# Weight splits in every second step, remainders of turned rows behind fewer sums, and the first attention operands split ahead of the last rotated heads

## The edit

It makes four changes. First, the weight blocks alternate between two buffers (the second is the space that later holds the queries), each is loaded a block earlier, and the splits stand in steps 0, 2, 4 and 6 of a block, the last two for the block after next; the remainder of a part stands two steps behind its high part. Second, the remainder of turned group g is subtracted behind the first min(g + 1, 4) sums of group g + 1, not behind all four, and for the first group TensorE runs the eight products with the high part of the rows before it waits for the remainder. Third, the first half of the first queries and the first two keys are split by ScalarE in the last two rotated steps, the first key's remainder stands directly behind the last rotary sum, and TensorE's first scores no longer wait for the last copied-out heads. Fourth, the first sequence's mask is made by VectorE, not by GpSimd. The loads of the new values of the first two sequences and of the second sequence's new queries and keys move behind the last store.

```diff
+        rope_blk = [wblk, v1_blk]
...
-            def load_block(n, split=None):
+            def load_block(n, split=None, buf=0):
                 if split is not None:
                     sp.wait_ge(wsplit_done, split)
-                sp.dma_start(wblk, wqkv[n, :, :, :] if isinstance(n, int) else
-                             wqkv[bass.ds(n, 1), :, :, :].rearrange("o p k n -> (o p) k n")).then_inc(wblk_in, DMA)
+                sp.dma_start(rope_blk[buf], wqkv[n, :, :, :] if isinstance(n, int) else
+                             wqkv[bass.ds(n, 1), :, :, :].rearrange("o p k n -> (o p) k n")).then_inc(blk_in[buf], DMA)
...
             load_block(NV_BLK, KC)
+            load_block(NV_BLK + 1, NV_BLK * KC, 1)
...
-            load_block(NV_BLK + 1, (NV_BLK + 1) * KC)
+            load_block(NV_BLK + 2, (NV_BLK + 1) * KC)
...
-                    if load and g == KC:
-                        load_block(n + (NV_BLK + 2), n * KC + (NV_BLK + 2) * KC)
+                    if load is not None and g == KC:
+                        load_block(n + (NV_BLK + 3), n * KC + (NV_BLK + 2) * KC, load)
...
                     if new and g == 2:
 
                         sp.wait_ge(rstored[0], (n * (G // 2) + 1) * DMA)
-                        for slot_new in range(2):
-                            sp.wait_ge(vstored[slot_new], NV_BLK * G // 2 * DMA)
-                        for slot_new in range(2):
-                            load_new(slot_new, slot_new)
-                            load_new_values(slot_new, slot_new)
-
-            with sp.Fori(0, ROPE_BLK - 5) as n:
-                store_rope(n, load=True)
+                        load_new(0, 0)
+                if new:
+                    load_new(1, 1)
+                    for s in range(2):
+                        sp.wait_ge(vstored[s], NV_BLK * G // 2 * DMA)
+                    for s in range(2):
+                        load_new_values(s, s)
+
+            store_rope(0, load=1)
+            with sp.Fori(0, (ROPE_BLK - 6) // 2) as h:
+                store_rope(h * 2 + 1, load=0)
+                store_rope(h * 2 + 2, load=1)
             for n in range(ROPE_BLK - 5, ROPE_BLK - 1):
                 slot, half = divmod(n - (ROPE_BLK - 5), 2)
-                store_rope(n, n + 2 < ROPE_BLK, (slot, half * NPP // 2, (half + 1) * NPP // 2))
+                store_rope(n, (n + 1) % 2 if n + 3 < ROPE_BLK else None, (slot, half * NPP // 2, (half + 1) * NPP // 2))
             store_rope(ROPE_BLK - 1, new=True)
...
             query_low(0, 0)
-            make_mask(0, 0)
             make_mask(1, 1)
             query_low(1, 1)
...
-            def rope_block(n, other, first=False, final=False):
+            def query_high(slot, half, landed=None):
+                if landed is not None:
+                    act.wait_ge(q_in[slot], landed)
+                part_of = slice(half * NQ_BLK // 2, (half + 1) * NQ_BLK // 2)
+                nc.scalar.activation(query_hi[slot][:, part_of, :], q_sb[slot][:, part_of, :], ACT.Copy).then_inc(query_hi_done, 1)
+
...
+            def rope_block(n, other, landed, first=False, final=False):
 
                 for g in range(G):
                     t = n * G + g
                     if g < G - 1 or not final:
                         root(t + 1, (g + 1) % 2)
+                    if final and g == G - 2:
+                        query_high(0, 0, DMA)
+                        key_high(0, 0, K_DMA, first=True)
+                    if final and g == G - 1:
+                        key_high(1, 1, first=True)
                     if g >= 1 or not first:
                         rope_out(t - 1, (g - 1) % 2, None if first and g < 3 else n * (G // 2) + (g - 1) // 2)
                     if g < G - 3 or not final:
                         square(t + 3, g + 3)
-                    if g < KC and not final:
-                        split_hi(g, other, (wblk_in, n * DMA + 3 * DMA) if g == 0 else None)
-
+                    if g in (0, 2) and not final:
+                        split_hi(g // 2 + 2, other, None, rope_blk[other])
+                    if g in (4, 6) and landed is not None:
+                        split_hi(g // 2 - 2, 1 - other, (blk_in[1 - other], landed) if g == 4 else None, rope_blk[1 - other])
+
+            for k in range(2):
+                split_hi(k, 1, (v1_in, 2 * DMA) if k == 0 else None, v1_blk)
             for t in range(2):
                 square(t, t, first=True)
             root(0, 0)
             square(2, 2)
-            rope_block(0, 1, first=True)
-            with act.Fori(0, (ROPE_BLK - 2) // 2) as h:
-                rope_block(h * 2 + 1, 0)
-                rope_block(h * 2 + 2, 1)
-            rope_block(ROPE_BLK - 1, 0, final=True)
+            rope_block(0, 1, 3 * DMA, first=True)
+            with act.Fori(0, NQ_BLK // 2 - 1) as h:
+                rope_block(h * 2 + 1, 0, h * DMA + 3 * DMA)
+                rope_block(h * 2 + 2, 1, h * DMA + 4 * DMA)
+            for n in range(NQ_BLK - 1, ROPE_BLK):
+                rope_block(n, (n + 1) % 2, (n // 2 + 3) * DMA if n + 2 < ROPE_BLK else None, final=n + 1 == ROPE_BLK)
             rope_out(ROPE_BLK * G - 1, 1, ROPE_BLK * G // 2 - 1)
...
             act.wait_ge(pad_zero, 2)
-            query_high(0, 0, DMA)
-            key_high(0, 0, K_DMA, first=True)
             query_high(0, 1)
-            key_high(1, 1, first=True)
             key_high(2, 2, first=True)
             key_high(3, 3, first=True)
             exponential(0, 0, 0)
...
             def project(s, slot, g, done):
 
                 group = slice(g * P, (g + 1) * P)
+                if done is vproj_done and s == 0 and g == 0:
+                    pe.wait_ge(xhi_done, 1)
+                    for k in range(KC):
+                        mm(bank(s), x_hi[:, k, group], w_hi[slot][:, k, :], start=k == 0, stop=False)
+                        mm(bank(s), x_hi[:, k, group], w_lo[slot][:, k, :], start=False, stop=False)
+                    pe.wait_ge(x1t_ready, 1)
+                    for k in range(KC):
+                        last = mm(bank(s), x_lo[:, k, group], w_hi[slot][:, k, :], start=False, stop=k == KC - 1)
+                    last.then_inc(done, 1)
+                    return
                 for k in range(KC):
                     mm(bank(s), x_hi[:, k, group], w_hi[slot][:, k, :], start=k == 0, stop=False)
                     mm(bank(s), x_hi[:, k, group], w_lo[slot][:, k, :], start=False, stop=False)
@@ -1115,7 +1139,7 @@
                         pe.wait_ge(wsplit_done, (n + 1) * KC)
                     else:
                         pe.wait_ge(vstage_ready, t - 1)
-                    if n == 0:
+                    if n == 0 and g >= 1:
                         pe.wait_ge(x1t_ready, g + 1)
                     project(n, n, g, vproj_done)
                     if n == 0 and g + 1 < G:
@@ -1216,9 +1240,11 @@
                 if i >= 1:
                     values(i - 1)
 
-            pe.wait_ge(rstage_ready, ROPE_BLK * G)
+            pe.wait_ge(qn_done, ROPE_BLK * G)
             pe.wait_ge(query_lo_done, 1)
             for n in range(2):
+                if n == 1:
+                    pe.wait_ge(rstage_ready, ROPE_BLK * G)
                 pe.wait_ge(key_lo_done, n + 1)
                 scores(n, 0, n)
             for i in range(G * STEPS):
@@ -1586,11 +1612,12 @@
                 dve.wait_ge(acc_done, G + n if k else g + 1)
                 nc.vector.scalar_tensor_tensor(acc[:, g, :], rows_sb[:, n % RROWS, :], weight_k[:, g, k:k + 1], acc[:, g, :],
                                                ALU.mult, ALU.add).then_inc(acc_done, 1)
-                if k == TOPK - 1 and g >= 1:
+                if k == min(g, TOPK) - 1:
                     x_low(g - 1)
             x_low(G - 1)
             for k in range(KC):
                 split_lo(NV_BLK, k, 0)
+            split_lo(NV_BLK + 1, 0, 1, v1_blk)
 
 
             heads = lambda a, slot: a[:, slot, :].rearrange("p (j d) -> p j d", j=REP)
@@ -1616,7 +1643,7 @@
                 dve.wait_ge(rs_done, t + 1)
                 nc.vector.tensor_tensor(rc[:, slot, :], rc[:, slot, :], rs[:, slot, :], ALU.add).then_inc(rope_done, 1)
 
-            def rope_block(n, other, tab, first=False, final=False):
+            def rope_block(n, other, tab, first=False, last=False, final=False):
 
                 for g in range(G):
                     t = n * G + g
@@ -1624,8 +1651,10 @@
                     if g >= 1 or not first:
                         rotate_sum(t - 1, (g - 1) % 2)
                     rotate_first(t, g, tab, first and g < 2)
-                    if 1 <= g <= KC and not final:
-                        split_lo(n + (NV_BLK + 1), g - 1, other)
+                    if g in (0, 2, 4) and not final:
+                        split_lo(n + (NV_BLK + 1), g // 2 + 1, other, rope_blk[other])
+                    if g == G - 2 and not last:
+                        split_lo(n + (NV_BLK + 2), 0, 1 - other, rope_blk[1 - other])
 
```

(44 more changed lines are left out.)

## The computation

```python
x = x + ffn0(cond0(x))            # top 4 of 16 experts per row, summed with weights
...
q = jnp.einsum('bsd,ed->bse', x, Wq).reshape(bsz, seqlen, HQ, D)   # 32 heads of 128
k = jnp.einsum('bsd,ed->bse', x, Wk).reshape(bsz, seqlen, HK, D)   # 8 heads
v = jnp.einsum('bsd,ed->bse', x, Wv).reshape(bsz, seqlen, HK, D)
q = _rmsnorm(q, q_norm_w)
k = _rmsnorm(k, k_norm_w)
q = _rope(q, pos)                 # t * cos plus swapped halves * sin
k = _rope(k, pos)
kc = k_cache[block_table]; vc = v_cache[block_table]               # 512 cached keys
scores = jnp.einsum('bqhd,bkhd->bhqk', q, k_all) * SCALE
scores = jnp.where(valid, scores, -1e30)
o = jnp.einsum('bhqk,bkhd->bqhd', jax.nn.softmax(scores), v_all)
```

## Baseline

| | |
|---|---|
| time, median of 3 runs | 1605.63 us (1598.41 to 1605.64) |
| time of the profiled execution | 1596.78 us |
| span of the profiled execution | 1594.3 us |
| TensorE busy | 1493.5 us (94%) |
| VectorE busy | 1185.0 us (74%) |
| ScalarE busy | 919.9 us (58%) |
| GpSimd busy | 586.0 us (37%) |
| DMA | 326.74 MB, 205 GB/s on average |

### Profiler output for the unedited kernel

One profiled execution on the slowest core, in us unless ns is written; L12 is line 12 of the kernel. 1 busy time (PEld: TensorE's weight loads), 2 busy tenths in 40 slices (PEclk: granted clock), 3 DMA queues, 4 the chain that ended last, 5 costly groups with the idle time before them and its releaser, 6 DMA issues.

```text
span 1594.3 us, 33021 instructions
## 1 busy us (share of the span) xinstructions
PE 1493.5 (94%) x9230; PEld 1268.2 (80%) x9231; DVE 1185.0 (74%) x2269; ACT 919.9 (58%) x2618; POOL 586.0 (37%) x537
## 2 busy tenths in 40 slices
PE   4999999995999999988999999999999999899898
PEld 3556666664777777767999999999999999788686
DVE  2667767776378888886888888888888888455663
ACT  2225556561366565556778787878787877223241
POOL 3012222215256666673444444444444442000200
PEclk9999999997999999997999999999999999999999
DMA  6414666326643436553888898888898895577531
GB/s 204 158 53 165 214 212 234 129 93 199 203 127 100 127 116 201 167 159 111 258 271 299 273 294 288 285 278 282 284 291 285 286 320 185 180 258 248 189 118 53
DMA packets 222402, 326.74 MB, mean 205 GB/s; under 512 B 22483, under 2 KB 162291, under 8 KB 218436
## 3 DMA queue, kind: packets, MB, share of 16 engines
q1 hardware_dynamic: 178196, 208.86, 41.0%
q0 software_dynamic: 24528, 84.78, 16.4%
q10 hardware_dynamic: 19552, 31.60, 5.4%
HBM read 266.57 MB, written 58.59 MB: 204 GB/s over the span
## 4 chain that ended last, share of the span: by engine, by line
PE 80%; DVE 5%; issue 4%; ACT 4%; DMA 4%; SPq 2%; POOL 1%; ACTq 1%; DVEq 0%; POOLq 0%
PE ps L1191 13%; PE ps L1177 7%; PE ps L1007 5%; PE ps L1105 4%; PE ps L1107 4%; PE ps L1106 4%; PE ps L1166 4%; PE ps L1164 4%; PE ps L1165 4%; PE ps L1193 3%; PE ps L1231 3%; PE ps L1232 3%; PE ps L1233 3%; PE ps L1031 3%; PE ps L1033 2%
## 5 line engine op out<-in xcount | busy, mean ns | idle before, releaser
L1191 PE MATMUL ps<-stage,cache 128*128 128x128 f32 x2048 | 270.3, 275 | 0.6 <-DVE ot_sb L1675 0.5
L1191 PEld LDWEIGHTS ps<-stage,cache 128*128 128x128 f32 x2048 | 250.9, 192 | 1.1 <-issue 1.0
L610 POOL DMA_INDIRECT cache<-in_v_pages,value_rows x120 | 134.7, 1123 | 232.4 <-PE ps L1193 203.1
L1661 DVE TENSOR_TENSOR key_lo<-cache,key_hi 128x544 fp32r<-128x544 f32 x256 | 203.0, 794 | 3.4 <-ACT key_hi L848 3.4
L822 ACT ACTIVATE p_all<-p_all,negmax 128x544 f32<-128x544 f32 x256 | 187.5, 733 | 3.3 <-DVE negmax L1647 3.3
L1647 DVE CUSTOM_DVE_ANT_0 p_all<-ps,mask_all 128x544 f32<-128x544 f32 x256 | 183.1, 716 | 3.5 <-POOL mask_all L629 2.1
L832 ACT ACTIVATE stage<-ps 128x256 f32<-128x256 f32 x256 | 98.4, 385 | 130.2 <-PE ps L1178 123.3
L1164 PE MATMUL ps<-key_hi,query_hi 128*128 128x288 f32 (+1 forms) x512 | 169.6, 331 | 3.3 <-DVE key_lo L1661 3.3
L1105 PE MATMUL ps<-w_hi,x_hi 128*128 128x512 f32 x384 | 158.7, 413 | 6.2 <-DVE x_lo L1578 5.2
L848 ACT ACTIVATE key_hi<-cache 128x544 fp32r<-128x544 f32 x256 | 163.7, 640 | 0.9 <-DMA cache<-in_k_pages 0.9
L1177 PE MATMUL ps<-ident,p_all 128*128 128x128 f32 x1024 | 155.4, 275 | 6.0 <-ACT p_all L822 6.0
(11 more groups left out here) (240 smaller groups left out, 3574.0 us busy)
## 6 DMA issues: line engine op xcount, KB each, us to landing
cache<-in_k_pages SPq DMA_DIRECT2D x512, 128.0 KB
cache<-in_experts SPq DMA_DIRECT2D x16, 1536.0 KB, 7.4
rope_dram<-stage SPq DMA_DIRECT2D x80, 256.0 KB, 2.5
q_all<-rope_dram SPq DMA_DIRECT2D x32, 512.0 KB, 4.0
arena<-o_dram SPq DMA_DIRECT2D x30, 448.0 KB, 3.9
arena<-inverse_dram SPq DMA_DIRECT2D x30, 448.0 KB, 4.8
routed_dram<-arena ACTq DMA_DIRECT2D x47, 256.0 KB, 2.0
wstage<-in_wqkv SPq DMA_DIRECT2D x11, 1024.0 KB, 5.6
```

The costliest lines, as they stand in the source:

```text
L1191: mm(bank(6)[:, 0:P], v_sb[slot][:, c, hk * D:(hk + 1) * D], pt_sb[n % 2][:, c * P:(c + 1) * P], start=c == 0, stop=False)
L1661: nc.vector.tensor_tensor(key_lo[:, slot, :, keys], k_sb[slot][:, :, keys], key_hi[n % RING][:, :].rearrange("p (c k) -> p c k", k=PSIZE), ...
```

## Measured

New time over old: 0.9925, so faster.

The changed kernel takes 1590.13 us (median of 5 runs, 1587.96 to 1596.35), the kernel before 1603.17 us beside it (median of 5, 1598.41 to 1605.64): a ratio of 0.9925, with a 95% interval of 0.9905 to 0.9946. The forecast was 1591 us. The profiled execution took 1589.01 us, its span is 1587.2 us.

The account below looks back on a forecast made before the run. TensorE was taken to bound the kernel, so the change only fills its holes: 5 + 4 + 4.5 = 13.5 us off 1605.63 us gives about 1592 us; predicted 1591 us, between 1580 and 1600 us.

Parts of the forecast that it names:

- Rotated steps: Steps around the rotary sums: 5 us of TensorE's 21.3 us of waits removed, a pair of steps taking about 6.9 us.
- Value projections: Start of the value projections: first remainder three sums earlier ends TensorE's 5.2 us wait, leaving about 4 us gain.
- First attention step: From last copy out to first masked maximum: early query and key splits and VectorE's mask gain about 4.5 us.
- The way to the other side: Rotated steps: split delays cost each of 36 pairs 0.4 us, 14 us, ending near 1606 us; within 0.5% 0.18, slower 0.05.

## Review

### Why the prediction was right

It forecast 1591 us from three independent gains, 5 + 4 + 4.5 = 13.5 us. The changed kernel took 1590.13 us against 1603.17, ratio 0.9925 (0.9905 to 0.9946), which is 12.0 us. Each gain was timed by making that part alone. That the forecast lies within 1 us of the measured time is partly luck: the parts alone add up to 10.6 us, all three terms came out smaller than forecast, and the sum was taken off 1605.63 us, 2.5 us more than the kernel before took beside the changed one.

- **Main cause.** The gain is spread over three places where TensorE stood idle. Alone, the weight splits in every second step gave 4.8 us (ratio 0.9970, interval 0.9953 to 0.9987), the new start of attention 3.4 us (0.9979, 0.9963 to 0.9995) and the earlier first remainder 2.4 us (0.9985, 0.9972 to 0.9998). Their product, 0.9934, is the whole effect within its interval.
- **Rotated steps: 5 us were forecast, 4.8 measured in time and 4.5 in the trace.** From the first rotary sum to the last it takes 268.97 us and not 273.49, and TensorE's idle time in this stretch fell from 20.1 to 15.7 us. The prediction said that the work of the splits stays on two paths and that a pair of steps would take about 6.9 us, not the 6.4 us of two free steps (steps without a split). The pair takes 6.89 us, a block of eight steps 27.65 us where it took 28.07. Spreading four splits over eight steps therefore kept most of the loss: free steps of 3.19 us would make a block of 25.5 us.
- **Why so little came from spreading the splits.** In one step of a pair VectorE runs without idle time, with a remainder of 1.23 us in it, and takes 3.70 us. In the next it waits 0.5 to 0.6 us for a root that stands on ScalarE behind a 0.65 us split. ScalarE's chain, the one with that split, holds the pair at 6.89 us. With ScalarE's split moved behind the next copy out, into idle time, a block fell to 26.6 us and the time to 1580.92 us (ratio 0.9873). With half of each remainder left out and ScalarE unchanged, a block stayed at 27.61 us: the remainder's step fell from 3.70 to 3.43 us and the other rose from 3.19 to 3.46. So shortening VectorE's side alone is worth next to nothing here, and moving ScalarE's split alone is worth 9 us (259.99 and not 268.97 us from the first rotary sum to the last).
- **Value projections: about 4 us were forecast, 2.4 measured in time (0.3 to 4.5).** The direction was right and the term too large: up to the first rotary sum the trace shows 3.1 us in the whole change and 1.35 us with this part alone, though the time by itself does not exclude 4 us. Counted from the first turn of summed rows, the first projection started 4.4 us earlier (1.90 us behind it and not 6.33), the next turn 3.7 us (6.92 and not 10.61) and the first rotary sum 3.1 us (64.49 and not 67.60). The 0.7 us between the first two went with the clock: TensorE had been idle in both kernels, the granted clock was 0.50 from 380 to 384 us, its level of 1.2 GHz, and the products stood 0.43 us apart. From the start of the first projection to the next turn it took 5.0 us where it had been 4.3. With this part alone the gathered rows took more: TensorE waited 2.32 us for the third group's remainder, behind a sum of VectorE that had waited 1.90 us for a gathered row. The prediction said that the rows come no faster and took off about 1 us for it; it did not ask which later group would then wait, nor how fast TensorE runs behind the removed wait.
- **First attention step: 4.5 us were forecast, 3.7 measured in the trace and 3.4 in time.** From the start of the last rotary sum to the first masked maximum it takes 5.85 us and not 9.51. Nearly two thirds of that are the mask: with the mask back on GpSimd it took 8.14 us, because that mask stands behind the second half of the queries, for which GpSimd waited 2.95 us. One thing was missed: GpSimd's first query remainder now starts 0.13 us ahead of the last rotary sum, which took 1.67 us and not 0.69. TensorE's wait for this sum grew from 1.40 to 2.37 us, so 1 us went back there.
- **The way to the other side did not happen.** It priced a collision of ScalarE's and VectorE's delays at 0.4 us more for each pair of steps. Pairs took 6.89 us, as forecast without it. The delays do not add: with half of each remainder left out VectorE's step was 0.27 us shorter and the pair as long as before.

### What to carry to other kernels

When a side job delays a loop of several engines, follow the job on each engine separately and ask which later step starts behind it; thinning it out helps only if no engine's chain is still as long as the loop. First look for a place in the engine's order that is followed by idle time: moving a 0.65 us split two instructions later was worth 9 us, while spreading it over twice the steps gave 4.8 us. An average over a pair is no bound where finished work cannot be stored ahead.

### What the runs showed of the hardware

A VectorE operation with two inputs in SBUF is held by GpSimd's products. In the changed kernel the remainder of 128x512 took 0.69 us at 430.85 us, where GpSimd was idle, and 1.23 us at 558.50 us, beside the second of these two products:

```profile
556.92 1.11 POOL L597 TENSOR_TENSOR p_all<-cache,ot_sb 128x256 f32<-128x256 f32 x1 [1.01 <-DVE cache L1630]
557.99 1.19 POOL L599 TENSOR_TENSOR p_all<-cache,ot_sb 128x256 f32<-128x256 f32 x1
```

GpSimd ends at 559.18 us, and the remainder that started at 558.50 ends at 559.73, 0.55 us later. With half the columns it took 0.96 us, starting at 562.50, while GpSimd's product ran until 563.18, so it ended 0.28 us later. The last rotary sum, started at 711.79, ended 0.55 us behind GpSimd's remainder (712.91). All three fit an operation that waits for the other to end and then does nearly all of its work, 0.55 us of the 0.69 that it takes alone and 0.28 us with half the columns; the profile books the wait as duration. The Trainium skill states this in "SBUF — State Buffer", section "Who interferes with whom": a VectorE instruction with two SBUF inputs contends with a GpSimd instruction that reads SBUF, and the later one blocks fully. By that rule, the trace agrees: halving the work saved 0.27 us of 1.23, the part that lies behind the block.
